# Filler matmuls in the gaps of a pipeline's fill, and a last group summed and stored in two halves

## The chip, the cores and the metric

The program runs on all 8 cores of one Trainium2 chip, each with its own half of one of four images. Cores do not talk to each other. The metric is the device time of the slowest core in microseconds; lower is better. Cores 0 to 3 are one die, 4 to 7 the other.

## What is computed

Input x is 4 images of 128 x 128 pixels with 128 channels. Per image, with all convolutions circular, 7 x 7 and per channel:

```
u  = layernorm(x)
h  = exp(log_h after 8 steps of a scan whose gate is A * sigmoid(conv(u, gate_A))
     and whose value is softplus(conv(u, B) * sigmoid(conv(u, gate_B))) + 1e-6)
x1 = x + h @ W_out + b_out
t  = layernorm(x1)
p  = softmax(t @ router_w + router_b);  the two largest of 8, scaled to sum 1
y  = x1 + sum over the two chosen experts e of p_e * (t @ expert_w[e] + expert_b[e])
```

The reference computes the convolutions by FFT. The change touches none of the arithmetic but the engine and the grouping of the last additions.

## The kernel before

Each core holds 64 rows of an image, cut into 128 blocks of 8 x 8 pixels. A block is a partition, and a pixel within the block is a tile: 64 tiles of 128 blocks x 128 channels. The program has two large parts.

**The convolution** (to about 134 us) makes `hs`, the result h of the scan, for all tiles, in 16 chunks of 8 channels: TensorE multiplies (L1283), ScalarE takes exponentials and logarithms (`gate_e`, `gate_l`, `gate_s`, `exp_neg`, `log_one`), VectorE adds and multiplies; its last piece is `softplus` (L1101), which writes `hs` for the last chunk in four quarters. Its products lie in the eight banks of PSUM, two for each of four chunks in flight.

**The mixture** takes the 64 tiles in Q = 16 groups of R = 4. One group n goes through these steps:

- TensorE `turn_h(n)` (L1292): transposes of the four tiles of h; ScalarE `h_copy` (L825) brings them from PSUM to `hT`; GpSimd `fix_corner` (L617) scales one column in groups that hold corner pixels.
- TensorE `project(n)` (L1309, L1310): b_out and h @ W_out. For n < 4 VectorE adds x in `residual` (L1127); later ScalarE copies (L832) and GpSimd adds (L644).
- VectorE `stat` and `moments` (L1133, L1145), ScalarE `log_var` and `root` (L859, L863), GpSimd `minus_mean` and `mean_root` (L598, L604): the layer norm's numbers. ScalarE `normalise` (L870) applies them.
- TensorE `turn_x(n)` (L1317), then ScalarE `x_high` (L838) and VectorE `x_low` (L1150): the normalised tiles as a high and a low f16 half.
- TensorE `router(n)` (L1327 to L1329), VectorE and GpSimd find the two largest and their shares; `wsel` holds eight weights per pixel; TensorE `turn_w` and `bias` add the experts' biases.
- TensorE `experts(n, r)` (L1358 to L1360), tile by tile: all eight experts, four in one bank and four in the next. VectorE `weigh` (L1204) multiplies the first four by their weights and adds them up in `acc`; ScalarE `weigh` (L852) multiplies the other four into `ys`, with no sum. GpSimd adds these four: `sum_pairs` (L650) and `sum_tiles` (L657) on two tiles at a time, and `final` (L662) on all four tiles, which adds `acc` and writes `outs`. SP stores `outs` (L498), 256 KB per group.

The order on each engine is fixed by a table of numbers. Time is counted in units u, four to a tile (`QUARTERS`), and a step with the number `ahead` is written for group n when u = 16 n - ahead; at equal u the order of `pieces` decides. So TURN_H = 109 puts `turn_h(n)` 109 units ahead of the first expert tile of its group, PROJECT = 92 and TURN_X = 52 the others; on TensorE `turn_h(n + 1)` comes just ahead of `project(n)`, and `turn_x(0)` behind `project(2)`. SUM_PAIRS, SUM_TILE and FINAL are negative: behind their tile. Semaphores (`wait_ge`) hold each step until its inputs are there and its output's place is free. The fill, from `turn_h(0)` to the first `experts`, works with some engines idle.

Between the two parts stand fillers (L1367), matmuls of the identity matrix by itself whose result nobody reads:

```
p.wait_ge(prep, PREP_ALL)
p.wait_ge(val, CHUNKS - PSLOTS + 1)
p.wait_ge(gate_exp, CHUNKS - PSLOTS + 1)
for k in range(FILLERS):
    p.matmul(PS[:, 0], ident[:, :], ident[:, :].unsqueeze(1).broadcast_to([128, 4, 128]),
             start=True, stop=True)
```

Of the kernel before, what the change touches and what calls it, by code (L numbers as in the profile page):

```python
# [16 lines left out]
NB, H, W, C = 4, 128, 128, 128  # L17
# [24 lines left out]
def metaformer_half_image(nc, xb, xt, xcorner, A_kernel, B_kernel, gate_A_kernel, gate_B_kernel, W_out, b_out,  # L42
# [3 lines left out]
    ALU = mybir.AluOpType  # L46
# [4 lines left out]
    R = 4  # L51
    Q = NPX // R
# [3 lines left out]
    HALF = E // 2  # L56
# [23 lines left out]
    with ctx:  # L80
# [6 lines left out]
        def sem(name):  # L87
            return ctx.enter_context(nc.semaphore(name))
# [47 lines left out]
        ys = wk[:, 0:R * HALF * C].rearrange("p (r n) -> p r n", r=R)  # L136
        xc = wk[:, 4 * RC:6 * RC].rearrange("p (s r c) -> p s r c", s=2, r=R)
        OD = 3
        outs = wk[:, 6 * RC:(6 + OD) * RC].rearrange("p (s r c) -> p s r c", s=OD, r=R)
        ysum = wk[:, 10 * RC:11 * RC].rearrange("p (r c) -> p r c", r=R)  # L140
        hT = wk[:, 9 * RC:10 * RC].rearrange("p (r w) -> p r w", r=R)
        acc = outs
# [17 lines left out]
        ident = sb("ident", [128, 128], f16)  # L160
# [65 lines left out]
        PS = pb("PS", [128, 8, 512], f32)  # L226
# [106 lines left out]
        sum_b = sem("sum_b")  # L333
        acc_init = sem("acc_init")
        out_ready = sem("out_ready")
        out_sent = [sem(f"out_sent{i}") for i in range(OD)]

        block = ctx.enter_context(nc.Block())
# [62 lines left out]
        W_SCALE, W_HIGH, SPREAD_LOW, TURN_W, W_COPY, BIAS, START_SUM = 14, 12, 12, 8, 9, 3, 3  # L401
        SUM_PAIRS, SUM_TILE, FINAL = -8, -12, -23
        VECTOR_STEPS = 4
        FILLERS = 38
        TURNS = range(-TURN_H, (Q + 2) * R * QUARTERS)

        def due(pieces, u):

            for piece, ahead in pieces:
                n, rest = divmod(u + ahead, R * QUARTERS)  # L410
                if rest == 0 and 0 <= n < Q:
                    yield piece, n
# [11 lines left out]
        def _(sp):  # L424
# [67 lines left out]
            for k in range(XLOADS):  # L492
                sp.dma_start(xin[:, k * LSTEPS:(k + 1) * LSTEPS],
                             xt[:, k * LSTEPS * R:(k + 1) * LSTEPS * R].rearrange("p (s r) c -> p s r c", r=R))\
                  .then_inc(x2_in[k], 16)
            for n in range(Q):
                sp.wait_ge(out_ready, n + 1)
                sp.dma_start(out[:, n * R:(n + 1) * R], outs[:, n % OD]).then_inc(out_sent[n % OD], 16)  # L498
            for k in range(OD):
                sp.wait_ge(out_sent[k], 16 * len(range(k, Q, OD)))  # L500

        @block.gpsimd
        def _(g):
# [148 lines left out]
            def sum_tiles(n, r):  # L652
                g.wait_ge(sum_a, (n * R + r) // 2 + 1)

                wait_from_one(g, out_ready, n)
                two = ys[:, r:r + 2]
                g.tensor_tensor(ysum[:, r:r + 2], two[:, :, 0:C], two[:, :, C:2 * C], ALU.add).then_inc(sum_b, 1)  # L657

            def final(n):
                g.wait_ge(sum_b, (n + 1) * R // 2)  # L660
                g.wait_ge(dve_part, (n + 1) * R * HALF)
                g.tensor_tensor(outs[:, n % OD], acc[:, n % OD], ysum, ALU.add).then_inc(out_ready, 1)  # L662


            count = [0]
# [30 lines left out]
                      (final, FINAL))  # L696
            for u in TURNS:
                for n, r in due_tile(u, SUM_PAIRS):
                    if r % 2 == 0:
                        sum_pairs(n, r)  # L700
                for n, r in due_tile(u, SUM_TILE):
                    if r % 2 == 0:
                        sum_tiles(n, r)
                for piece, n in due(pieces, u):
                    piece(n)

# [201 lines left out]
        def _(v):  # L908
# [312 lines left out]
            for u in TURNS:  # L1221
# [4 lines left out]
                for piece, n in due(pieces, u):  # L1226
                    piece(n)

        @block.tensor
        def _(p):  # L1230
            p.wait_ge(consts, 5)
# [131 lines left out]
            p.wait_ge(prep, PREP_ALL)  # L1363
            p.wait_ge(val, CHUNKS - PSLOTS + 1)
            p.wait_ge(gate_exp, CHUNKS - PSLOTS + 1)
            for k in range(FILLERS):
                p.matmul(PS[:, 0], ident[:, :], ident[:, :].unsqueeze(1).broadcast_to([128, 4, 128]),  # L1367
                         start=True, stop=True)
            pieces = ((turn_h, TURN_H), (project, PROJECT), (turn_x, TURN_X), (router, ROUTER), (turn_w, TURN_W),
                      (bias, BIAS))  # L1370
            for u in TURNS:
                for n, r in due_tile(u):
                    experts(n, r)
                for piece, n in due(pieces, u):
                    piece(n)


def build_program():
# [67 lines left out]
```

## Time and profile before

| | |
|---|---|
| time, median of 3 runs | 315.84 us (315.08 to 316.81) |
| the profiled execution | 317.36 us |
| its span on the slowest core (core 6) | 315.8 us |
| spans of the eight cores | 309.5 to 315.8 us |
| TensorE busy (its span's share) | 236.8 us (75%) |
| VectorE | 254.2 us (80%) |
| ScalarE | 240.8 us (76%) |
| GpSimd | 188.7 us (60%) |
| mean granted TensorE clock, core 6 / core 5 | 0.945 / 0.979 |

The span runs from the first to the last instruction of a core; the time of the execution has some time outside of it. The profile gives each instruction's start and duration, what ended the idle time ahead of it, and the clock that TensorE was granted, as a share of 2.4 GHz: 1.00 is that, 0.50 is 1.2 GHz. In rows, PE is TensorE (PEld its weight loads), DVE VectorE, ACT ScalarE, POOL GpSimd, SPq the queue of SP.

### The profile page before, as it was taken

The page shows a single profiled execution, that of the slowest core. Times are in us where ns is not written, and L with a number is a line of the kernel's source. Part 1 is how long each engine was busy: PE and PEld are TensorE (multiplying, and loading weights), DVE is VectorE, ACT ScalarE, POOL GpSimd, SP SyncE. Part 2 cuts the span into 40 slices and gives each one's busy share as a digit, 9 for nine tenths or more (in the row PEclk, how much of TensorE's full clock was granted, in tenths as well). Part 3 has the DMA queues.
Part 4 walks back from the last instruction along what each step waited for, and adds up shares of the span by engine and source line. Part 5 has one row for each costly group of instructions (what it writes and reads, how often), then busy time and mean ns, then how long its engine had stood idle before and what let it go on. Part 6 is the DMA issues. An engine that isn't in the chain of part 4 may idle for free.

```text
span 315.8 us, 9204 instructions; the slowest of 8 cores (309.5 to 315.8 us)
## 1 busy us (share of the span) xinstructions
PE 236.8 (75%) x2243; PEld 155.8 (49%) x2243; DVE 254.2 (80%) x980; ACT 240.8 (76%) x666; POOL 188.7 (60%) x386
## 2 busy tenths in 40 slices
PE   0006465869999999968889888889888787768770
PEld 0003122339999999457765545455555353323220
DVE  3788999871478989843769999999999899998872
ACT  2488889961798999925979888898889987866661
POOL 8700000039998870421345877888877977777774
PEclk9999968799999999975979999999999999999997
DMA  7974312521566660960000100001000100100010
GB/s 177 304 204 103 100 25 88 199 78 48 193 203 191 220 195 29 316 217 0 1 3 1 37 9 27 35 34 36 34 3 35 36 33 35 36 34 3 34 66 33
DMA packets 13314, 27.31 MB, mean 86 GB/s; under 512 B 4601, under 2 KB 6159, under 8 KB 13263
## 3 DMA queue, kind: packets, MB, share of 16 engines
q1 hardware_dynamic: 13263, 26.74, 26.7%
q8 instruction: 19, 0.31, 0.4%
q14 instruction: 32, 0.26, 0.3%
HBM read 21.81 MB, written 4.93 MB: 85 GB/s over the span
## 4 chain that ended last, share of the span: by engine, by line
DVE 28%; PE 27%; issue 23%; ACT 11%; DMA 3%; SPq 2%; POOL 2%; DVEq 2%; POOLq 1%; ACTq 0%
DVE work L1204 11%; PE PS L1283 8%; PE PS L1310 6%; DVE stats L994 4%; PE PS L1358 3%; PE PS L1360 3%; PE PS L1359 3%; DVE mi L1176 3%; DMA hs<-xb 3%; DVE XN L1037 2%; ACT work L801 2%; DVE oh L1184 2%; ACT work L778 2%; PE PS L1292 1%; ACT work L852 1%
## 5 line engine op out<-in xcount | busy, mean ns | idle before, releaser
L1204 DVE SCALAR_TENSOR_TENSOR work<-PS,wsel,work 128x128 f32<-128x128 f32 x256 | 85.1, 342 | 12.3 <-PE PS L1360 3.3
L852 ACT ACTIVATE work<-PS,wsel 128x128 f32<-128x128 f32 x256 | 81.7, 378 | 15.5 <-PE PS L1360 12.7
L1358 PE MATMUL PS<-weh,XN 128*128 128x512 f16 x128 | 48.3, 378 | 24.4 <-DVE work L1204 23.4
L1283 PE MATMUL PS<-toep,XN 128*128 128x48 f16 (+1 forms) x1152 | 54.3, 212 | 1.6 <-DVE XN L1042 1.6
L1283 PEld LDWEIGHTS PS<-toep,XN 128*128 128x128 f16 x1152 | 54.2, 100 | 1.9 <-issue 1.9
L1360 PE MATMUL PS<-weh,XN 128*128 128x512 f16 x128 | 48.4, 378 | 0.0
L1359 PE MATMUL PS<-wel,XN 128*128 128x512 f16 x128 | 48.4, 378 | 0.0
L650 POOL TENSOR_TENSOR work<-work 128x512 f32<-128x512 f32 x32 | 40.5, 1266 | 4.3 <-ACT work L852 4.2
L1358 PEld LDWEIGHTS PS<-weh,XN 128*128 128x128 f16 x128 | 12.3, 96 | 45.2 <-issue 37.4
L534 POOL MEMSET cga<- 128x49 f32 x1 | 0.1, 140 | 54.1 <-ACT cxT L771 54.1
L1248 PE MATMUL PS<-XN,perm 128*128 128x512 f16 x40 | 19.8, 495 | 13.1 <-DVE XN L1037 7.4
L870 ACT ACTIVATE work<-XN,nmr,rstd 128x128 f32<-128x128 f32 x64 | 28.9, 533 | 0.0
L1310 PE MATMUL PS<-wf,work 128*128 128x128 f32 x128 | 27.8, 344 | 0.0
L1310 PEld LDWEIGHTS PS<-wf,work 128*128 128x128 f32 x128 | 23.2, 226 | 2.5
L657 POOL TENSOR_TENSOR work<-work 128x256 f32<-128x256 f32 x32 | 23.2, 724 | 1.1 <-POOL work L650 0.8
L994 DVE BATCH_NORM_STATS2 stats<-hs 128x6 f32<-128x128 f32 x85 | 17.5, 277 | 6.9 <-DMA hs<-xb 6.8
L1101 DVE SCALAR_TENSOR_TENSOR hs<-work 128x512 f32<-128x512 f32 (+1 forms) x19 | 21.9, 1166 | 1.1 <-ACT work L805 1.1
L662 POOL TENSOR_TENSOR work<-work 128x512 f32<-128x512 f32 x16 | 20.3, 1267 | 0.4 <-POOL work L657 0.4
L1360 PEld LDWEIGHTS PS<-weh,XN 128*128 128x128 f16 x128 | 12.4, 97 | 15.2
L732 ACT ACTIVATE hs<-hs,nmr,rstd 128x128 f32<-128x128 f32 x47 | 19.8, 589 | 0.0
L1078 DVE TENSOR_SCALAR work<-work 128x512 f32<-128x512 f32 x16 | 8.8, 551 | 13.5 <-ACT work L778 13.5
L1249 PE MATMUL PS<-XN,perm 128*128 128x448 f16 x40 | 19.2, 480 | 0.0
(159 smaller groups left out, 580.5 us busy)
## 6 DMA issues: line engine op xcount, KB each, us to landing
toep<-tap_table SPq DMA_DIRECT2D x64, 169.8 KB
hs<-xb SPq DMA_DIRECT2D x10, 512.0 KB, 5.3
XN<-xt SPq DMA_DIRECT2D x8, 512.0 KB, 7.5
y<-work SPq DMA_DIRECT2D x16, 256.0 KB, 2.0
raw<-expert_w SPq DMA_DIRECT2D x1, 512.0 KB
tap_table<-toep SPq DMA_DIRECT2D x2, 238.0 KB, 3.9
hs<-xb SPq DMA_DIRECT2D x1, 320.0 KB, 3.1
tap_table<-work SPq DMA_DIRECT2D x16, 14.9 KB, 2.0
```

Of the source, the lines that this page charges most:

```text
L650: g.tensor_tensor(two[:, :, 0:2 * C], two[:, :, 0:2 * C], two[:, :, 2 * C:4 * C], ALU.add).then_inc(sum_a, 1)
L657: g.tensor_tensor(ysum[:, r:r + 2], two[:, :, 0:C], two[:, :, C:2 * C], ALU.add).then_inc(sum_b, 1)
L852: ins = a.activation(ys[:, r, e * C:(e + 1) * C], PY[2 * (r % 2) + 1][:, e * C:(e + 1) * C], ACT.Copy, scale=wsel[:, n % TD, r, HALF + e:H ...
L870: ins = a.activation(xc[:, n % 2, r], x1[:, n, r], ACT.Identity, scale=rstd[:, n % 4, r:r + 1], bias=nmr[:, n % 2, r:r + 1])
L994: ins = v.bn_stats(stats[:, k % 2, b], xload[:, k % XB, b])
L1101: v.scalar_tensor_tensor(out=hs[:, px, m * CH:(m + 1) * CH], in0=t_v[:, m % VD].rearrange("p (c n) -> p n c", c=CH)[:, px], scalar=0.0, in ...
L1204: v.scalar_tensor_tensor(out=acc[:, n % OD, r], in0=PY[2 * (r % 2)][:, e * C:(e + 1) * C], scalar=wsel[:, n % TD, r, e:e + 1], in1=acc[:, ...
L1283: ins = p.matmul(into[:, :, :, lo:hi], XN[:, c, xl, s * WB:s * WB + NBLK], taps[:, :, :, u:u + hi - lo, wl], start=t == 0, stop=t == len(t ...
L1310: ins = p.matmul(PW[:, r], hT[:, r], wf[:, :], start=False, stop=True)
L1358: p.matmul(bank, hi, wh[s], start=True, stop=False)
L1359: p.matmul(bank, hi, wl[s], start=False, stop=False)
L1360: ins = p.matmul(bank, lo, wh[s], start=False, stop=True)
```

## The change

There are two parts, and they share nothing.

On TensorE the fillers between the parts become 42 instead of 38, and a function `filler(bank, count)` puts four more behind `turn_h(0)` and behind `project(0)`, `project(1)` and `project(2)`. These write PSUM bank `PY[3]`, which is first used for a result by the second tile of `experts`.

For the last group, n = 15, the sums are split by tiles. GpSimd keeps tiles 0 and 1: `sum_pairs`, `sum_tiles`, and a `first_half_final` on 128 x 256 elements in place of `final(15)`. Its steps for tiles 2 and 3 go to VectorE, at the end of its program: the pair sum, the tile sum and the final addition, each waiting for the one before. SP stores the group in two halves of 128 KB, each when its half is ready. Semaphores `last_pairs`, `last_tiles` and `last_out` are new.

```diff
--- before.py
+++ after.py
@@ -333,6 +333,9 @@
         sum_b = sem("sum_b")
         acc_init = sem("acc_init")
         out_ready = sem("out_ready")
+        last_pairs = sem("last_pairs")
+        last_tiles = sem("last_tiles")
+        last_out = sem("last_out")
         out_sent = [sem(f"out_sent{i}") for i in range(OD)]
 
         block = ctx.enter_context(nc.Block())
@@ -401,7 +404,7 @@
         W_SCALE, W_HIGH, SPREAD_LOW, TURN_W, W_COPY, BIAS, START_SUM = 14, 12, 12, 8, 9, 3, 3
         SUM_PAIRS, SUM_TILE, FINAL = -8, -12, -23
         VECTOR_STEPS = 4
-        FILLERS = 38
+        FILLERS, GAP_FILLERS, COLD_GROUPS = 42, 4, 3
         TURNS = range(-TURN_H, (Q + 2) * R * QUARTERS)
 
         def due(pieces, u):
@@ -493,11 +496,16 @@
                 sp.dma_start(xin[:, k * LSTEPS:(k + 1) * LSTEPS],
                              xt[:, k * LSTEPS * R:(k + 1) * LSTEPS * R].rearrange("p (s r) c -> p s r c", r=R))\
                   .then_inc(x2_in[k], 16)
-            for n in range(Q):
+            for n in range(Q - 1):
                 sp.wait_ge(out_ready, n + 1)
                 sp.dma_start(out[:, n * R:(n + 1) * R], outs[:, n % OD]).then_inc(out_sent[n % OD], 16)
+            n, mid = Q - 1, R // 2
+            sp.wait_ge(out_ready, Q)
+            sp.dma_start(out[:, n * R:n * R + mid], outs[:, n % OD, 0:mid]).then_inc(out_sent[n % OD], 16)
+            sp.wait_ge(last_out, 1)
+            sp.dma_start(out[:, n * R + mid:(n + 1) * R], outs[:, n % OD, mid:R]).then_inc(out_sent[n % OD], 16)
             for k in range(OD):
-                sp.wait_ge(out_sent[k], 16 * len(range(k, Q, OD)))
+                sp.wait_ge(out_sent[k], 16 * (len(range(k, Q, OD)) + (k == n % OD)))
 
         @block.gpsimd
         def _(g):
@@ -657,9 +665,17 @@
                 g.tensor_tensor(ysum[:, r:r + 2], two[:, :, 0:C], two[:, :, C:2 * C], ALU.add).then_inc(sum_b, 1)
 
             def final(n):
-                g.wait_ge(sum_b, (n + 1) * R // 2)
-                g.wait_ge(dve_part, (n + 1) * R * HALF)
-                g.tensor_tensor(outs[:, n % OD], acc[:, n % OD], ysum, ALU.add).then_inc(out_ready, 1)
+                if n < Q - 1:
+                    g.wait_ge(sum_b, (n + 1) * R // 2)
+                    g.wait_ge(dve_part, (n + 1) * R * HALF)
+                    g.tensor_tensor(outs[:, n % OD], acc[:, n % OD], ysum, ALU.add).then_inc(out_ready, 1)
+
+            def first_half_final():
+                g.wait_ge(sum_b, Q * R // 2 - 1)
+                g.wait_ge(dve_part, (Q * R - R // 2) * HALF)
+                half = slice(0, R // 2)
+                g.tensor_tensor(outs[:, (Q - 1) % OD, half], acc[:, (Q - 1) % OD, half], ysum[:, half],
+                                ALU.add).then_inc(out_ready, 1)
 
 
             count = [0]
@@ -696,11 +712,13 @@
                       (final, FINAL))
             for u in TURNS:
                 for n, r in due_tile(u, SUM_PAIRS):
-                    if r % 2 == 0:
+                    if r % 2 == 0 and (n, r) != (Q - 1, R // 2):
                         sum_pairs(n, r)
                 for n, r in due_tile(u, SUM_TILE):
-                    if r % 2 == 0:
+                    if r % 2 == 0 and (n, r) != (Q - 1, R // 2):
                         sum_tiles(n, r)
+                    if (n, r) == (Q - 1, 0):
+                        first_half_final()
                 for piece, n in due(pieces, u):
                     piece(n)
 
@@ -1226,6 +1244,19 @@
                 for piece, n in due(pieces, u):
                     piece(n)
 
+            half = slice(R // 2, R)
+            two = ys[:, half]
+            v.wait_ge(act_part, Q * R)
+            v.tensor_tensor(two[:, :, 0:2 * C], two[:, :, 0:2 * C], two[:, :, 2 * C:4 * C], ALU.add)\
+             .then_inc(last_pairs, 1)
+            v.wait_ge(last_pairs, 1)
+            v.wait_ge(out_ready, Q - 1)
+            v.tensor_tensor(ysum[:, half], two[:, :, 0:C], two[:, :, C:2 * C], ALU.add).then_inc(last_tiles, 1)
+            v.wait_ge(last_tiles, 1)
+            v.wait_ge(dve_part, Q * R * HALF)
+            v.tensor_tensor(outs[:, (Q - 1) % OD, half], acc[:, (Q - 1) % OD, half], ysum[:, half],
+                            ALU.add).then_inc(last_out, 1)
+
         @block.tensor
         def _(p):
             p.wait_ge(consts, 5)
@@ -1363,9 +1394,12 @@
             p.wait_ge(prep, PREP_ALL)
             p.wait_ge(val, CHUNKS - PSLOTS + 1)
             p.wait_ge(gate_exp, CHUNKS - PSLOTS + 1)
-            for k in range(FILLERS):
-                p.matmul(PS[:, 0], ident[:, :], ident[:, :].unsqueeze(1).broadcast_to([128, 4, 128]),
-                         start=True, stop=True)
+            def filler(bank, count):
+                for k in range(count):
+                    p.matmul(bank, ident[:, :], ident[:, :].unsqueeze(1).broadcast_to([128, 4, 128]),
+                             start=True, stop=True)
+
+            filler(PS[:, 0], FILLERS)
             pieces = ((turn_h, TURN_H), (project, PROJECT), (turn_x, TURN_X), (router, ROUTER), (turn_w, TURN_W),
                       (bias, BIAS))
             for u in TURNS:
@@ -1373,6 +1407,8 @@
                     experts(n, r)
                 for piece, n in due(pieces, u):
                     piece(n)
+                    if (piece == turn_h and n == 0) or (piece == project and n < COLD_GROUPS):
+                        filler(PY[3], GAP_FILLERS)
 
 
 def build_program():
```

TensorE from the end of the convolution on, before (L1367 filler, L1292 `turn_h`, L1309 and L1310 `project`, L1317 `turn_x`; each row's "x" is its count):

```order
L1367 MATMUL PS<-ident 128x512 x38
L1292 MATMUL PS<-identf,hs 128x128 x8
L1309 MATMUL PS<-brow,ones 128x128
L1310 MATMUL PS<-wf,work 128x128
```

and now (L1399 filler, L1323 `turn_h`, L1340 and L1341 `project`):

```order
L1399 MATMUL PS<-ident 128x512 x42
L1323 MATMUL PS<-identf,hs 128x128 x4
L1399 MATMUL PS<-ident 128x512 x4
L1323 MATMUL PS<-identf,hs 128x128 x4
L1340 MATMUL PS<-brow,ones 128x128
L1341 MATMUL PS<-wf,work 128x128
```

`turn_h(0)` and `turn_h(1)`, in one row before, have four fillers between them.

TensorE at the end of `project(2)`, before and now (L1348 is `turn_x` now):

```order
L1309 MATMUL PS<-brow,ones 128x128
L1310 MATMUL PS<-wf,work 128x128
L1317 MATMUL PS<-identf,work 128x128 x4
L1292 MATMUL PS<-identf,hs 128x128 x4
```

```order
L1340 MATMUL PS<-brow,ones 128x128
L1341 MATMUL PS<-wf,work 128x128
L1399 MATMUL PS<-ident 128x512 x4
L1348 MATMUL PS<-identf,work 128x128 x4
L1323 MATMUL PS<-identf,hs 128x128 x4
```

The four fillers stand ahead of `turn_x(0)`, and so of `turn_h(4)` behind it.

GpSimd's last rows, before (L650 `sum_pairs`, L657 `sum_tiles`, L662 `final`):

```order
L662 TENSOR_TENSOR work<-work 128x512
L650 TENSOR_TENSOR work<-work 128x2x256
L657 TENSOR_TENSOR work<-work 128x256
L650 TENSOR_TENSOR work<-work 128x2x256
L657 TENSOR_TENSOR work<-work 128x256
L662 TENSOR_TENSOR work<-work 128x512
```

and now (L671 `final`, L658 `sum_pairs`, L665 `sum_tiles`, L677 `first_half_final`), and under them VectorE's last rows now (L1222 `weigh`, then the three new steps; before, they ended with `weigh`):

```order
L671 TENSOR_TENSOR work<-work 128x512
L658 TENSOR_TENSOR work<-work 128x2x256
L665 TENSOR_TENSOR work<-work 128x256
L677 TENSOR_TENSOR work<-work 128x256
```

```order
L1222 SCALAR_TENSOR_TENSOR work<-PS,wsel,work 128x128 x18
L1250 TENSOR_TENSOR work<-work 128x2x256
L1254 TENSOR_TENSOR work<-work 128x256
L1257 TENSOR_TENSOR work<-work 128x256
```

GpSimd has three rows fewer of the second half and one of half size; VectorE has three more behind its last `weigh`.

## Rows read from the trace of the kernel before

**Rows 1.** The page's first line, and two of the cores: span, mean granted clock.
```profile
span 315.8 us, 9204 instructions; the slowest of 8 cores (309.5 to 315.8 us)
...
core 2: 311.6 us, clock 0.966
...
core 4: 312.6 us, clock 0.954
```

**Rows 2.** Stretches of core 6, last core 4: length, PE, PEld, DVE, ACT, POOL, PEclk, DMA.
```profile
134.30:137.87 3.57, 1.55 (x13) 1.35 (x14) 1.50 (x4) 1.09 (x2) 2.11 (x6) 1.00 0.98 316
137.87:151.52 13.65, 11.72 (x55) 10.06 (x53) 6.14 (x28) 6.28 (x16) 1.33 (x7) 0.50 0.12 42
151.52:158.35 6.83, 5.30 (x62) 4.66 (x60) 4.67 (x32) 6.50 (x19) 2.78 (x10) 1.00 0.00 1
158.35:161.76 3.41, 3.33 (x17) 3.11 (x17) 2.96 (x26) 2.00 (x7) 1.16 (x6) 0.50 0.01 2
...
137.03:143.85 6.82, 5.89 (x29) 5.19 (x27) 1.94 (x9) 1.19 (x3) 0.43 (x2) 0.50 0.24 90
```

**Rows 3.** TensorE in time: core 6 (4 rows), core 4 (1), core 7 (4): start, duration.
```profile
125.79 8.36 PE L1367 MATMUL PS<-ident 128*128 128x512 f16 x38
135.39 0.63 PE L1292 MATMUL PS<-identf,hs 128*128 128x128 f32 x4 [1.23 <-DVE hs L1101]
136.95 0.63 PE L1292 MATMUL PS<-identf,hs 128*128 128x128 f32 x4 [0.93 <-ACT work L825]
...
158.43 0.27 PE L1309 MATMUL PS<-brow,ones 128*128 128x128 bf16 x1 [0.75 <-POOL work L617]
...
135.00 0.63 PE L1292 MATMUL PS<-identf,hs 128*128 128x128 f32 x4 [1.19 <-DVE hs L1101]
...
135.91 0.63 PE L1292 MATMUL PS<-identf,hs 128*128 128x128 f32 x4 [1.18 <-DVE hs L1101]
...
143.24 0.63 PE L1292 MATMUL PS<-identf,hs 128*128 128x128 f32 x4 [0.93 <-ACT work L825]
...
145.03 0.60 PE L1317 MATMUL PS<-identf,work 128*128 128x128 f32 x4
146.13 0.63 PE L1292 MATMUL PS<-identf,hs 128*128 128x128 f32 x4 [0.49 <-ACT work L825]
```

**Rows 4.** L1358, cores 6, 4, 7: ns min/median/max, first and last start.
```profile
L1358 PE MATMUL PS<-weh,XN x128: 376/378/379, 163.1 to 307.4; 128*128 128x512 f16 x128
...
L1358 PE MATMUL PS<-weh,XN x128: 376/378/379, 159.9 to 304.1; 128*128 128x512 f16 x128
...
L1358 PE MATMUL PS<-weh,XN x128: 376/378/379, 158.0 to 302.4; 128*128 128x512 f16 x128
```

**Rows 5.** ScalarE of core 7 in time, then its waits from 144 to 158 us.
```profile
145.29 0.69 ACT L825 ACTIVATE work<-PS,eps_h 128x512 f32<-128x512 f32 x1
145.88 0.59 ACT L838 ACTIVATE XN<-PS 128x512 f16<-128x512 f32 x1
...
ACT work L825 <- issue: 0.2, 1, 0.2
ACT lnv L859 <- DVE mv L1145: 0.2, 1, 0.2
```

**Rows 6.** Core 6's end in time; L1092 over the whole span.
```profile
308.42 1.72 DVE L1204 SCALAR_TENSOR_TENSOR work<-PS,wsel,work 128x128 f32<-128x128 f32 x4 [0.22 <-PE PS L1360]
...
307.58 0.72 POOL L657 TENSOR_TENSOR work<-work 128x256 f32<-128x256 f32 x1 [0.20 <-POOL work L650]
...
312.06 1.26 POOL L662 TENSOR_TENSOR work<-work 128x512 f32<-128x512 f32 x1 [0.20 <-POOL work L657]
...
L1092 DVE SCALAR_TENSOR_TENSOR work<-work x7: 692/693/1797, 85.2 to 126.5; 128x512 f32<-128x512 f32 x7
```

**Rows 7.** What the core's DMAs moved, GB/s, 311 to 316.5 us in 40 slices.
```profile
GB/s 0 0 0 0 0 0 0 0 0 0 0 0 0 0 0 0 0 0 0 0 0 0 0 149 417 402 357 417 164 0 0 0 0 0 0 0 0 0 0 0
```

**Rows 8.** Core 6 from 100 to 120 us, columns as in rows 2.
```profile
100.00:120.00 20.00, 20.00 (x428) 20.00 (x426) 18.81 (x23) 17.67 (x32) 14.84 (x19) 1.00 0.61 198
```

## The prediction

> **What bounds the kernel now.** I read the spans of the cores first, then the fill of the mixture's pipeline, then the end. The time is that of the slowest core, and in the profiled execution this is core 6 with 315.8 us; core 4 has 312.6, and of the six others the longest is core 2 with 311.6 [rows 1]. The execution took 317.36 us, so 1.56 us lie outside the span. The median of the runs is 315.84, 1.5 us less than the execution that was profiled; the sum below is made against the profiled one.
>
> What sets core 6 apart stands in its windows [rows 2]. Up to 137.87 us its granted clock is 1.00 (2.4 GHz), with TensorE busy for 1.55 of 3.57 us; then it is 0.50 (1.2 GHz) for 13.65 us, 1.00 for 6.83 us, and 0.50 again for 3.41 us. Ahead of the first fall TensorE had idle gaps of 1.23 and 0.93 us [rows 3]: the first ends when VectorE has the first rows of hs (L1101), the second when ScalarE has copied hT (L825). From `turn_h(0)` to the first expert matmul (L1358) core 6 takes 163.1 - 135.4 = 27.7 us, core 7, whose clock stays at 1.00, 158.0 - 135.9 = 22.1 us [rows 3, 4]. From there to the end the two are alike: 315.8 - 163.1 = 152.7 and 310.8 - 158.0 = 152.8 us. So whatever is won or lost before the first expert reaches the end in full. Core 4 has 159.9 - 135.0 = 24.9 us, 2.8 more than core 7 [rows 3, 4]. Two cores of eight fell; the others have the same gaps and did not. With eight cores it is likely that in each execution some core falls, and that core is the time.
>
> The end [rows 6]: VectorE's last weighted sum ends at 308.42 + 1.72 = 310.14. GpSimd then has three steps behind each other, which end at 312.06 + 1.26 = 313.32. To the end of the span there are 2.5 us more, the last store.
>
> **The change, part by part.**
>
> *42 fillers for 38.* 38 take 8.36 us [rows 3], of which the last one's duration is 0.38 (as a matmul of the same shape in L1358's row), so one comes every (8.36 - 0.38) / 37 = 0.216 us. Four more take 0.86 us. They lie in the gap ahead of `turn_h(0)`, which is 1.23 us in core 6 and 1.18 in core 7: cost 0. Where that gap is shorter the cover is thin; beyond it each filler would put 0.216 us on the path.
>
> *4 fillers behind `turn_h(0)`, `project(0)` and `project(1)`.* Each four take 0.86 us. The gaps there show 0.93 us of idle time (core 6 ahead of 136.95, core 7 ahead of 143.24, and the one between them is the same), and the array is free some 0.2 us before the last matmul's end, since matmuls overlap [rows 3]. They fit with 0.1 to 0.3 us to spare at the full clock: cost 0. Behind each stands `turn_h` of the next group, which waits for ScalarE's copy anyway.
>
> *4 fillers behind `project(2)`.* There is no gap: `turn_x(0)` (L1317) starts right behind at 145.03, with no idle time [rows 3]. So it starts 0.86 us later. Waiting for it is ScalarE: `x_high(0)` (L838) starts at 145.88, back to back with the copy ahead of it that ends at 145.98 [rows 5]. With `turn_x(0)` at 145.03 + 0.86 = 145.89, done 0.60 later and 0.1 for the release, `x_high(0)` starts at 146.6: 0.7 late. Behind it ScalarE's queue holds the norm of the next group, its logarithm and root, and the copies of hT. In the next 14 us ScalarE waits for 0.4 us in all [rows 5], so at most that is absorbed. `turn_h(4)`, at 146.13 behind an idle 0.49 us, comes 0.2 late by the same push. Bounds: 0 (all absorbed, if another chain is the longer) and +0.86. I take +0.6, since ScalarE's row, the nearest, leaves 0.3 to 0.7.
>
> *What the fillers give.* In the 3.57 us of [rows 2] they turn 1.55 us of busy time into more than 3; the first 38 had the clock at 1.00 in all cores up to 134 us, so matmuls of this kind hold it. I expect no core to fall at the first gaps. That takes core 6's 5.6 us away, and core 4's 2.8, and the slowest core is then core 2: 311.6. It is a gain of 4.2 us against this execution, not of 5.6.
>
> *What is late next.* Core 6 fell a second time at 158.35 [rows 2], where TensorE waited for GpSimd (L617) ahead of `project(5)`, 0.75 us idle [rows 3]. The change has no filler in those gaps, and all cores have them; cores that today are at half clock by then, or pass well, may fall there. Price: 17.06 us at half clock cost core 6 5.6 us, or 0.33 per us, and 6.82 us cost core 4 2.8, or 0.41 (the length of its stretch is in [rows 2]); a stretch of 3.41 us then costs 1.1 to 1.4, say 1.2. One core in eight showed it; that one of eight does in a given execution is likely, and mostly it will not be the one that is slowest otherwise (the cores without a fall lie from 309.5 to 311.6 [rows 1]). I add 0.5 of the 1.2.
>
> *The end.* GpSimd keeps the first two tiles of the last group: its final of half size, as long as L657 with 0.72 us for 256 elements, can start when L657 ends at 307.58 + 0.72 = 308.3, and ends by 309.2, with the first store behind it on SP; that is before VectorE is through. VectorE does the rest from 310.14 on. Its pair sum is 128x512 in SBUF, as L1092: 693 ns at the median and 1797 at the longest. The two steps of 128x256 lie between 342 ns (L1204, 128x128) and 693: 0.46 each. Between steps that wait for each other there is 0.10 us in L1204's chain (4 in 1.72 us at 0.35 each), and with two waits to decode up to the 0.22 that stands before L1204 at 308.42; I take 0.1, 0.15 and 0.15. So 0.69 + 0.46 + 0.46 + 0.4 = 2.0, the end at 312.15 instead of 313.32: a gain of 1.2. The Trainium skill (VectorE: DVE Perf Modes, the TRN2 errata section) gives (N + 151) / 0.96 ns for an fp32 tensor_tensor, an estimate of 0.42 us for 256 elements; by it the gain would be 0.08 more, and the 693 ns for 512 agree with it. The store is 128 KB instead of 256: 256 KB take some 0.65 us at the 402 to 417 GB/s of [rows 7], half of that 0.3. Together -1.5. Bounds: -0.4 (the pair sum at the longest 1797, if GpSimd's half final lies beside it) and -2.0. The nearest row is the median, since GpSimd should be idle by then. SP issues one store more, at about 309.3, ahead of the last one and 3 us before it is wanted: 0.
>
> **Sum.** 311.6 + 0.6 + 0.5 - 1.5 = 311.2 us of span, with the 1.56 outside 312.8. Against the profiled execution that is -4.6, against the median 315.84 it is -3.0, or -1.0%. About 0.5% (1.6 us, so 314.26) is what a measurement of this kernel can tell from no change.
>
> **Rivals.**
>
> - *Nothing falls and the delay is absorbed.* For it: seven of eight cores showed no second fall, and another chain may cover ScalarE. 311.6 - 1.5 + 1.56 = 311.7. Chance 0.13.
> - *The fall moves to the late gaps and lasts.* For it: core 6's second fall, and that those gaps stay open. Against: it ended when the experts filled TensorE. With core 4's price of 2.8 on a core between the earliest and the slowest, 310.6 + 0.6 - 1.5 + 2.8 + 1.56 = 314.1, on core 2 315.1. I say 314.6. Chance 0.10.
> - *The end gains nothing.* VectorE's three steps are slowed by GpSimd's last or the store is not shorter: 312.8 + 1.5 = 314.3. Chance 0.05.
> - *The fillers do not count.* The clock falls as before and only the end is gained: the median's 315.84 - 1.5 + 0.6 = 314.9. Against it: the 38 that hold the clock today. Chance 0.04.
> - *Slower: the clock falls ahead of the fillers' effect and stays down.* Then each filler takes twice as long, 4 in 1.72 us. Behind `project(0)` and `project(1)` a cold core has the same 0.93 us idle and some 0.2 of overlap, so each costs 0.6, and behind `project(2)` all 1.7: +2.9 on the slowest core. Core 6 gives 315.8 - 1.5 + 2.9 + 1.56 = 318.8. It decides from the point where a stretch at half clock covers all three places, as core 6's did, 137.87 to 151.52. Against it: core 6 rose while TensorE was busy without a gap, and the fillers close gaps. Chance 0.05.
> - *The added activity itself costs clock.* From 100 to 120 us the granted clock is 1.00 with TensorE busy for all of the 20 us [rows 8] (the seven other cores have the same two numbers), which is denser than the fill with its fillers. If it nevertheless went to 0.81 for the 22 us of the fill, the loss would be (1/0.81 - 1) / (1/0.5 - 1) = 0.23 of core 6's 0.33 per us: +1.7, so 314.5. Chance 0.03. The Trainium skill (TensorE: Matmul & The Clock Gate, the part on the peak-current limiter) says that three cores of a die with dense matmuls take the die to 13/16 of the clock, which speaks against adding matmuls on all cores; by that rule the sum is this 314.5, and the trace does not agree with it in this kernel.
>
> **How the numbers follow.** The forecast has 0.60; its own range is 312.0 to 313.6 (the delay from 0 to 0.86, the late fall from 0 to 1.2, the end between -2.0 and -1.0). For 8 in 10 the range takes in the favourable rival and most of the others up to 314.9, and below 311.2: 311.2 to 314.9. Faster by over 0.5%: 0.60 + 0.13 + some of the late fall, the end and the clock (0.07) = 0.80. Slower: 0.05. Within 0.5%: 0.15.
>
> **What would show it.** No core with a granted clock under 1.00 between 134 and 150 us; first expert matmul about 22.7 us behind `turn_h(0)` in cores that never fall, against 22.1; `turn_x(0)` 0.86 us later against `turn_h(0)` (before: 9.12 in core 7), and `x_high(0)` with it; any fall near `turn_h(6)`, 17 to 18 us behind `turn_h(0)`. At the end three VectorE rows of about 0.69, 0.46 and 0.46 us, the last to end some 2.0 us behind the last weighted sum, with GpSimd through by 1 us before it. Wrong would be a core at 0.50 right behind the fillers, or 152.7 us from the first expert to the end (151.2 expected).

## The result, and the profile after

The changed kernel takes 313.17 us at the median of 20 runs (before: 315.73 at the median of 20). Two of the 20 (322.55 and 323.0 us), and two of the six runs of e10 below, were slower executions in which the cores of one die show a lower clock, as some of the kernel before are too; the ratios leave such runs out, and without them the medians are 313.0 us here and 312.64 us for e10. The ratio to the kernel before is 0.990, with a 95% interval from 0.988 to 0.992: 1.0% faster. The profiled execution took 312.57 us, with a span of 310.9 us on core 6, its slowest. The forecast was 312.8 us, from a span of 311.2.

No core is at half clock at the first gaps any more. The windows of core 6 after (columns as in [rows 2]), and for the late fall also core 7:

```profile
135.10:139.00 3.90, 3.49 (x24) 2.28 (x23) 1.50 (x4) 0.91 (x2) 2.06 (x5) 1.00 0.98 301
155.22:158.63 3.41, 3.38 (x17) 3.11 (x17) 2.92 (x26) 2.00 (x8) 1.12 (x5) 0.50 0.01 2
...
153.44:156.85 3.41, 3.41 (x17) 2.92 (x16) 2.78 (x25) 2.06 (x9) 0.98 (x5) 0.50 0.01 2
```

Around `turn_h(0)` and behind it TensorE is busy for 3.49 of 3.90 us, against 1.55 of 3.57 in [rows 2], and the clock stays at 1.00. In two cores, 6 and 7, it falls later, for 3.41 us each. A core's mean clock over the whole execution shows a long early fall in runs without a profile as well: cores at half clock for 6.83 us or more at the first gaps have 0.957 or less in the profiled executions, and cores that never fell there or later have 0.965 or more. In the runs that the ratios use, 30 of 39 of the kernel before have a core at 0.957 or less, and none of 18 of the change.

TensorE of core 0 in time (start, duration), from the last of the 42 fillers (L1399) on; L1323 is `turn_h`, L1348 `turn_x`:

```profile
132.63 2.11 PE L1399 MATMUL PS<-ident 128*128 128x512 f16 x9
134.66 0.63 PE L1323 MATMUL PS<-identf,hs 128*128 128x128 f32 x4
135.13 1.03 PE L1399 MATMUL PS<-ident 128*128 128x512 f16 x4
136.22 0.63 PE L1323 MATMUL PS<-identf,hs 128*128 128x128 f32 x4
...
143.79 1.03 PE L1399 MATMUL PS<-ident 128*128 128x512 f16 x4
144.65 0.60 PE L1348 MATMUL PS<-identf,work 128*128 128x128 f32 x4
145.09 0.60 PE L1323 MATMUL PS<-identf,hs 128*128 128x128 f32 x4
```

`turn_h(1)` starts 136.22 - 134.66 = 1.56 us behind `turn_h(0)`, as before (136.95 - 135.39 in [rows 3]): the four fillers between them are free. So are the four more ahead of `turn_h(0)`: in every core, before and after, it starts 0.58 or 0.59 us behind the start of VectorE's `softplus` rows that it waits for, also in cores 0 and 5 of the changed kernel, where TensorE has no idle time left ahead of it. The four ahead of `turn_x(0)` are not. It starts 144.65 - 134.66 = 9.99 us behind `turn_h(0)`, against 9.12 before. Waiting for it is ScalarE, here in time on the same core (L843 is the copy of hT, L856 `x_high`):

```profile
144.05 0.69 ACT L843 ACTIVATE work<-PS,eps_h 128x512 f32<-128x512 f32 x1
145.35 0.60 ACT L856 ACTIVATE XN<-PS 128x512 f16<-128x512 f32 x1 [0.61 <-PE PS L1348]
```

In [rows 5] `x_high(0)` stood back to back with the copy ahead of it. Now it has an idle 0.61 us before it, which `turn_x` (L1348) ends. The first expert matmul (L1389) and its last, cores 0 and 6 (ns min/median/max, first and last start):

```profile
L1389 PE MATMUL PS<-weh,XN x128: 376/378/379, 157.4 to 301.8; 128*128 128x512 f16 x128
...
L1389 PE MATMUL PS<-weh,XN x128: 376/378/379, 159.9 to 304.1; 128*128 128x512 f16 x128
```

Core 0 has a fill (from the first start of `turn_h` to the first expert matmul) of 157.4 - 134.7 = 22.7 us. Core 6, which fell late, has 159.9 - 136.0 = 23.9. A core's span is the start of its `turn_h(0)`, its fill and what follows. That start lies between 134.1 us (core 7) and 136.5 us (core 2), so a late fall makes core 6 (136.0) the slowest, while core 7, which fell for as long, has one of the shorter spans (308.9 us).

The end on core 6 in time, as [rows 6]; L1222 is the last weighted sum, L677 GpSimd's half final, L1250 to L1257 the three new steps, SPq L504 and L506 the two stores:

```profile
305.13 1.72 DVE L1222 SCALAR_TENSOR_TENSOR work<-PS,wsel,work 128x128 f32<-128x128 f32 x4 [0.23 <-PE PS L1391]
305.21 0.72 POOL L677 TENSOR_TENSOR work<-work 128x256 f32<-128x256 f32 x1 [0.20 <-POOL work L665]
306.01 0.33 SPq L504 DMA_DIRECT2D y<-work  x1
306.76 0.68 DVE L1250 TENSOR_TENSOR work<-work 128x512 f32<-128x512 f32 x1
307.61 0.43 DVE L1254 TENSOR_TENSOR work<-work 128x256 f32<-128x256 f32 x1 [0.17 <-DVE work L1250]
308.21 0.42 DVE L1257 TENSOR_TENSOR work<-work 128x256 f32<-128x256 f32 x1 [0.17 <-DVE work L1254]
308.71 0.33 SPq L506 DMA_DIRECT2D y<-work  x1
```

VectorE is through at 308.63, 1.8 us behind its last weighted sum at 306.85; GpSimd's three steps took 3.2 us from there in [rows 6]. GpSimd is idle from 305.93 on, so the pair sum meets nobody and takes 0.68 us.

### The profile page after: what moved, and what is told of

It reads as the page before. It is cut to its first block, busy times and chain, and to the rows that moved or that the text cites. A ratio compares the mean times of both kernels' runs of the same rounds, so it can differ in the third digit from the quotient of the medians.

```text
span 310.9 us, 9249 instructions; the slowest of 8 cores (307.9 to 310.9 us)
## 1 busy us (share of the span) xinstructions
PE 236.1 (76%) x2263; PEld 153.1 (49%) x2263; DVE 255.4 (82%) x983; ACT 240.7 (77%) x666; POOL 186.2 (60%) x384
## 4 chain that ended last, share of the span: by engine, by line
DVE 30%; PE 26%; issue 24%; ACT 11%; DMA 3%; SPq 3%; DVEq 2%; ACTq 0%; POOL 0%; POOLq 0%
DVE work L1222 13%; PE PS L1314 8%; PE PS L1341 5%; DVE stats L1012 4%; PE PS L1389 3%; PE PS L1391 3%; PE PS L1390 3%; DMA hs<-xb 3%; DVE mi L1194 3%; DVE XN L1055 2%; ACT work L819 2%; DVE oh L1202 2%; ACT work L796 2%; ACT work L801 1%; PE PS L1399 1%
## 5 line engine op out<-in xcount | busy, mean ns | idle before, releaser
L1222 DVE SCALAR_TENSOR_TENSOR work<-PS,wsel,work 128x128 f32<-128x128 f32 x256 | 85.1, 342 | 12.3 <-PE PS L1391 4.3
L1389 PE MATMUL PS<-weh,XN 128*128 128x512 f16 x128 | 48.3, 378 | 24.3 <-DVE work L1222 23.0
L658 POOL TENSOR_TENSOR work<-work 128x512 f32<-128x512 f32 x31 | 39.3, 1267 | 2.9 <-ACT work L870 2.8
L1389 PEld LDWEIGHTS PS<-weh,XN 128*128 128x128 f16 x128 | 12.3, 96 | 45.1 <-issue 37.3
L1341 PE MATMUL PS<-wf,work 128*128 128x128 f32 x128 | 24.2, 312 | 0.0
L665 POOL TENSOR_TENSOR work<-work 128x256 f32<-128x256 f32 x31 | 22.5, 727 | 0.9 <-POOL work L658 0.6
L1119 DVE SCALAR_TENSOR_TENSOR hs<-work 128x512 f32<-128x512 f32 (+1 forms) x19 | 21.9, 1163 | 1.1 <-ACT work L823 1.1
L1341 PEld LDWEIGHTS PS<-wf,work 128*128 128x128 f32 x128 | 20.3, 200 | 1.9
L671 POOL TENSOR_TENSOR work<-work 128x512 f32<-128x512 f32 x15 | 19.0, 1267 | 0.2 <-POOL work L665 0.2
```

The source lines that it names most:

```text
L658: g.tensor_tensor(two[:, :, 0:2 * C], two[:, :, 0:2 * C], two[:, :, 2 * C:4 * C], ALU.add).then_inc(sum_a, 1)
L1119: v.scalar_tensor_tensor(out=hs[:, px, m * CH:(m + 1) * CH], in0=t_v[:, m % VD].rearrange("p (c n) -> p n c", c=CH)[:, px], scalar=0.0, in ...
L1222: v.scalar_tensor_tensor(out=acc[:, n % OD, r], in0=PY[2 * (r % 2)][:, e * C:(e + 1) * C], scalar=wsel[:, n % TD, r, e:e + 1], in1=acc[:, ...
L1341: ins = p.matmul(PW[:, r], hT[:, r], wf[:, :], start=False, stop=True)
L1389: p.matmul(bank, hi, wh[s], start=True, stop=False)
```

## The experiments

The numbers that tell the theories apart are, for each of the eight cores, the fill (from the first start of `turn_h` to that of the experts' first matmul) and the rest (from there to the end of the span). Both are worked out from the same two rows as above, and vary by 0.1 us through their rounding. Each line is one profiled execution. Diffs are cut to the lines that matter; those against another kernel than the change are marked.

```
kernel                     fill of cores 0 to 7, us                   rest, us
before                     21.9 22.0 22.1 22.1 24.9 21.9 27.7 22.1    152.7 to 153.0
the change                 22.7 22.7 22.8 22.7 22.8 22.7 23.9 23.8    151.0 to 151.2
e1_end_only                22.0 22.1 24.8 22.0 23.6 21.9 27.7 21.9    151.0 to 151.1
e2_fillers_only            23.6 22.8 22.8 22.7 22.7 23.9 22.8 22.8    152.7 to 152.8
e3_two_projects            22.0 22.0 22.0 22.0 22.1 22.7 22.1 22.7    151.0 to 151.2
e4_two_projects_late_gap   22.0 21.9 21.9 22.0 22.0 22.0 21.9 22.0    151.0 to 151.3
e6_first_gap_only          22.9 21.9 21.9 21.9 22.1 23.0 21.9 22.1    150.9 to 151.1
e7_eight_per_gap           25.4 25.5 25.4 25.4 26.2 25.4 25.4 25.5    150.9 to 151.1
e8_one_store               22.7 23.4 22.8 22.7 22.7 22.7 22.7 22.8    151.3 to 151.4
e9_seven_fillers           22.2 22.1 22.1 21.9 21.9 22.0 22.1 22.1    151.0 to 151.1
e10_change_again           22.7 22.6 22.8 23.6 22.7 22.6 23.8 22.8    151.0 to 151.1
e11_42_alone               22.1 22.0 22.0 22.1 22.1 22.1 22.1 22.1    150.9 to 151.1
e12_seven_again            21.9 22.0 22.1 22.0 22.1 22.1 22.0 21.9    150.9 to 151.1
```

### One part alone

```diff
-        FILLERS, GAP_FILLERS, COLD_GROUPS = 42, 4, 3
+        FILLERS, GAP_FILLERS, COLD_GROUPS = 38, 0, 0
```

> Fillers as before (38, none in the gaps), the end in two halves. My theory: the two parts add up, and this one is worth 1.5 us on every core whatever the clock does: 151.2 us from the first expert matmul to the end (152.7 before), 22.1 us from turn_h(0) to the first expert in cores that do not fall, and one or two cores at half clock at the first gaps as before, so some 314.2 us. Rival (the end was hidden behind the slow core's other waits, and the measured 2.6 us are all of the clock): 152.7 us to the end and 315.7 us.

Measured: 314.83 us (313.76 to 316.18), ratio 0.998 (0.995 to 1.002). The rest is 151.0 to 151.1 us on all cores, 1.7 less than before, whatever the clock did. Three of eight cores (2, 4 and 6) fell at the first gaps, and core 6 repeats the story of [rows 2] nearly to the row:

```profile
137.66:151.31 13.65, 11.72 (x55) 10.05 (x53) 6.14 (x28) 6.28 (x16) 1.33 (x7) 0.50 0.13 47
158.14:161.56 3.42, 3.35 (x17) 3.11 (x17) 2.96 (x26) 2.00 (x7) 1.16 (x6) 0.50 0.01 2
```

The ratio alone does not show the gain: it says 0.2% with an interval of 0.7%, where 1.7 us would be 0.5%, and the median is 0.6 us over the 314.2 expected. The slowest core's time depends on which core falls and for how long. It is the rest, core by core, that shows the gain.

The other part alone, the kernel before with the fillers of the change and no other edit (against before; the function `filler` and its calls are left out here):

```diff
-        FILLERS = 38
+        FILLERS, GAP_FILLERS, COLD_GROUPS = 42, 4, 3
```

> Only the fillers (42, and 4 in each of four places), the end as before. My theory: no core falls at the first gaps, 22.7 us from turn_h(0) to the first expert, 152.7 to the end, 313.17 + 1.5 = 314.7 us. Rival (the clock is not what the fillers change, or it costs as much as it gives): 315.7 us or more, with cores of 24.9 and 27.7 us of fill still there.

Measured: 314.19 us (313.55 to 316.68), ratio 0.995 (0.992 to 0.998). No fall at the first gaps; two cores (0 and 5) fell late, with 23.6 and 23.9 us. The rest is 152.7 to 152.8 us. In fill and rest both parts do what the theory says, and add up: the change has the fill of the one and the rest of the other. The two ratios make 0.993 together, against 0.990 for the change, a difference inside their intervals.

The two kernels with 38 first fillers and none in the gaps also say which cores fell at the first gaps. TensorE's idle time ahead of `turn_h(0)` is not the same in all cores (the asterisk marks a fall):

```
idle ahead of turn_h(0), cores 0 to 7, us
before        0.70  1.20  1.22  0.75  1.19* 0.98  1.23* 1.18
e1_end_only   1.18  0.99  1.17* 1.25  1.23* 0.70  1.21* 1.19
```

All five falls are among the eleven cores with 1.17 us or more, and none among the five with 0.99 or less. Six of the eleven did not fall; what sets them apart no run here settles.

### The fillers ahead of `turn_x(0)`

```diff
-        FILLERS, GAP_FILLERS, COLD_GROUPS = 42, 4, 3
+        FILLERS, GAP_FILLERS, COLD_GROUPS = 42, 4, 2
```

> The change, without the four fillers behind project(2). My theory, that these stand ahead of turn_x(0) with no gap and put 0.6 us on every core: turn_x(0) 9.1 us behind turn_h(0) instead of 9.8 or more, fill 22.1 us, each core 0.6 us shorter, 312.6 us, unless a core falls there. Rival (the delay is absorbed on ScalarE, and the 0.6 us come from fillers in the other gaps that run over): fill stays at 22.7 us, 313.2 us. A second rival: without them the clock falls at the third gap, and the time goes back to over 314 us.

Measured: 311.68 us (311.18 to 313.25), ratio 0.987 (0.982 to 0.991). The fill is 22.0 us, 0.7 less than in the change. `turn_x(0)` and `x_high(0)` of core 0, whose `turn_h(0)` starts at 135.8:

```profile
144.94 0.60 PE L1348 MATMUL PS<-identf,work 128*128 128x128 f32 x4
...
145.79 0.59 ACT L856 ACTIVATE XN<-PS 128x512 f16<-128x512 f32 x1
```

`turn_x(0)` is back at 9.1 us, and ScalarE has no idle time ahead of `x_high(0)`. The delay was real, and both rivals fall: it did not come from the other gaps, and no core fell early without these four. The gain is larger than expected (311.68 against 312.6). Part of it may be that the two late falls of the profiled execution cost 0.7 us each here, against 1.2 and 1.1 in the change; no run separates this.

The other direction, eight fillers in each place:

```diff
-        FILLERS, GAP_FILLERS, COLD_GROUPS = 42, 4, 3
+        FILLERS, GAP_FILLERS, COLD_GROUPS = 42, 8, 3
```

> The change with eight fillers in place of four in each of the four places. The gaps have room for five. My theory: every filler beyond them is on the path: 8 x 0.216 = 1.73 us against 1.1 us of room behind turn_h(0), project(0) and project(1), 0.6 us each, and 1.7 us ahead of turn_x(0), so fill 22.0 + 1.9 + 1.5 = 25.4 us and 315.9 us. Rival (ScalarE or VectorE sets the pace in the fill and absorbs TensorE's delay): fill under 23.8 us.

Measured: 314.98 us (314.6 to 315.71), ratio 0.995 (0.991 to 0.998). The fill is 25.4 to 25.5 us in seven cores, the number expected; core 4, with 26.2, fell late. The time is 0.9 us under the 315.9 expected, and why is not shown. TensorE of core 0:

```profile
134.66 0.63 PE L1323 MATMUL PS<-identf,hs 128*128 128x128 f32 x4 [0.38 <-DVE hs L1119]
135.12 1.89 PE L1399 MATMUL PS<-ident 128*128 128x512 f16 x8
136.85 0.60 PE L1323 MATMUL PS<-identf,hs 128*128 128x128 f32 x4
...
145.60 1.89 PE L1399 MATMUL PS<-ident 128*128 128x512 f16 x8
147.33 0.60 PE L1348 MATMUL PS<-identf,work 128*128 128x128 f32 x4
```

`turn_h(1)` comes 2.19 us behind `turn_h(0)`, not 1.56, and `turn_x(0)` 12.67 us, not 9.12. TensorE's order is fixed, and a filler that finds no gap is a delay of 0.216 us for all that stands behind it.

### Where the clock falls

Three fillers in the late gap, beside the edit of e3:

```diff
+                    if piece == turn_h and n == 6:
+                        filler(PY[3], 3)
```

> As the kernel before it in this list, and three fillers behind turn_h(6), in the idle 0.75 us ahead of project(5) where cores 6 and 7 fell in the changed kernel. My theory: no core falls between 134 and 300 us, no core has a fill of over 22.3 us, 0.3 to 0.6 us less than the kernel without them, so 312.1 us. Rival (the late fall does not touch the slowest core often enough, or the fillers delay project(5)): the same 312.6 us, or fill over 22.5 us on all cores.

Measured: 311.56 us (310.92 to 311.85), ratio 0.985 (0.982 to 0.989). No core below a clock of 1.00 between 134 and 300 us, and a fill of 21.9 to 22.0 us on all eight. Against e3 the median is 0.1 us less, inside its noise, and not the 0.3 to 0.6 that I expected. The highest run is 311.85, against 313.25 in e3, but that is one run of six. The fall itself is told by counting cores: without fillers in the late gap 14 of 80 cores fell there (the ten profiled executions that leave it open), with them none of 24 (e4, e9 and e12). For comparison, the late gap and the fall of core 5 in e3:

```profile
153.84 0.22 PE L1340 MATMUL PS<-brow,ones 128*128 128x128 bf16 x1 [0.75 <-POOL work L625]
...
154.33:157.74 3.41, 3.25 (x17) 2.42 (x16) 2.40 (x23) 2.41 (x10) 1.06 (x6) 0.50 0.02 7
```

The fillers behind `project`, taken away:

```diff
-        FILLERS, GAP_FILLERS, COLD_GROUPS = 42, 4, 3
+        FILLERS, GAP_FILLERS, COLD_GROUPS = 42, 4, 0
```

> The change with 42 fillers and the four behind turn_h(0), but none behind project(0) to project(2). My theory now: the falls at 137 to 138 us come from the idle time just ahead of and behind turn_h(0), and the gaps behind project are short enough beside their work; so no core falls there, fill 22.0 us, and the time is that of e3, 311.7 us. Rival (each gap has to be filled): cores at half clock between 137 and 146 us, fills of 23.5 to 27.7 us, 313 us or more.

Measured: 311.95 us (311.55 to 313.02), ratio 0.987 (0.980 to 0.995). No fall before 153 us; two cores fell late, with 22.9 and 23.0 us. With the gaps around `turn_h(0)` covered, those of 0.93 us behind `project` need no filler.

Seven added fillers instead of twenty: 38 at first, four behind `turn_h(0)`, and the three of e4 (against e4):

```diff
-        FILLERS, GAP_FILLERS, COLD_GROUPS = 42, 4, 2
+        FILLERS, GAP_FILLERS, COLD_GROUPS = 38, 4, 0
```

> The new end, 38 first fillers as before, four behind turn_h(0) and three behind turn_h(6), none elsewhere: 7 added fillers where the change adds 20. My theory: these two places decide, so no core falls between 134 and 300 us, fill 22.0 us on all cores, and 311.6 us as e4. Rival (the first idle 0.7 to 1.2 us or the gaps behind project still let the clock fall): one or more cores with a fill of 23.5 us or more, 313 us.

Measured: 311.46 us (311.25 to 312.32), ratio 0.986 (0.979 to 0.993). No core fell between 134 and 300 us. TensorE of core 7, with the late gap closed:

```profile
136.53 0.63 PE L1323 MATMUL PS<-identf,hs 128*128 128x128 f32 x4 [1.20 <-DVE hs L1119]
137.00 1.03 PE L1399 MATMUL PS<-ident 128*128 128x512 f16 x4
...
153.67 0.63 PE L1323 MATMUL PS<-identf,hs 128*128 128x128 f32 x4 [0.48 <-ACT work L843]
154.13 0.81 PE L1399 MATMUL PS<-ident 128*128 128x512 f16 x3
155.04 0.22 PE L1340 MATMUL PS<-brow,ones 128*128 128x128 bf16 x1
```

The last three runs went to one chip together:

> The change itself, unaltered, beside the two kernels of this list on one chip. Both theories: fill 22.7 us, 151.1 to the end, about 313.1 us; it is the measure for the other two.

> The new end, 42 first fillers, none in any gap. It asks which of the two places around turn_h(0) decides. My theory: the idle 0.3 to 0.4 us that is left ahead of turn_h(0) and the 0.93 us behind it leave TensorE busy enough in most cores, so falls are rarer than in the end-only kernel (three cores of eight) but not gone: 0 to 2 cores with a fill of 23.5 us or more, 312.5 to 313.5 us. Rival A (only the gap behind turn_h(0) matters): as many falls as with 38, 314.8 us. Rival B (the four more at the start do it all): no early fall, 311.7 us.

> The kernel with seven added fillers once more, for its distance to the change on one chip. My theory: 1.2 to 1.6 us less than the change (0.6 to 0.7 of the delay ahead of turn_x(0), the rest the late falls), 311.5 us. Rival (the two differ by the chip's mood): within 0.5 us of the change.

Their edits: none; `42, 0, 0` in place of `42, 4, 3`; and e9 unaltered. Measured:

| kernel | median, us (lowest to highest) | ratio to before |
|---|---|---|
| e10_change_again | 312.64 (312.41 to 313.3) | 0.987 (0.982 to 0.993) |
| e11_42_alone | 311.58 (311.34 to 313.46) | 0.985 (0.980 to 0.990) |
| e12_seven_again | 311.54 (311.23 to 311.79) | 0.984 (0.979 to 0.988) |

My expectation for e11 missed. I took the gap behind `turn_h(0)` to be needed in some cores; with 42 alone no core of eight fell, and the median is 311.58: rival B was right. With 38 and nothing else three cores fell (e1). So either four more fillers ahead of `turn_h(0)` or four behind it kept the clock; the change has both. In e11 the idle time around `turn_h(0)` is 0.33 us ahead of it and 0.93 behind, here on core 1, against up to 1.25 and 0.93 with 38:

```profile
136.65 0.63 PE L1323 MATMUL PS<-identf,hs 128*128 128x128 f32 x4 [0.33 <-DVE hs L1119]
138.21 0.63 PE L1323 MATMUL PS<-identf,hs 128*128 128x128 f32 x4 [0.93 <-ACT work L843]
```

Eight cores of one execution are few where five of 16 fell with 38. The mean clocks of all runs add to them: 10 of 12 runs of e1 have a core at 0.957 or less, none of the six of e11, and none of 80 runs, counted as above, of all kernels with added fillers together. One of the six runs of e11 went to 313.46; its slowest core (4, with 311.8 us) has a mean clock of 0.973, so it was no long fall, and a short one can't be told by this. The lowest mean clock in e11 is 0.959, on core 1 of another run, and what happened there is not known. In the profiled execution of e11 no core fell in the late gap either, though it is open there.

e12 is 1.1 us below the change on the same chip (312.64 - 311.54), a little less than the 1.2 to 1.6 expected and more than the rival's 0.5. Of it 0.7 is the delay ahead of `turn_x(0)`; I put the other 0.4 down to the late falls, which these medians do not show by themselves.

### The two stores

The last group goes out in one store, and SP's last wait counts one store less (that line is left out here):

```diff
-            sp.wait_ge(out_ready, Q)
-            sp.dma_start(out[:, n * R:n * R + mid], outs[:, n % OD, 0:mid]).then_inc(out_sent[n % OD], 16)
-            sp.wait_ge(last_out, 1)
-            sp.dma_start(out[:, n * R + mid:(n + 1) * R], outs[:, n % OD, mid:R]).then_inc(out_sent[n % OD], 16)
+            sp.wait_ge(out_ready, Q)
+            sp.wait_ge(last_out, 1)
+            sp.dma_start(out[:, n * R:(n + 1) * R], outs[:, n % OD]).then_inc(out_sent[n % OD], 16)
```

> The change, but the last group stored by one DMA of 256 KB when both halves are ready. My theory: the half size of the last store was worth 0.2 to 0.3 us of the 1.5 us, so 151.3 us from the first expert to the end instead of 151.1, and 0.2 us more in all. Rival (the store's fixed time is all of it, or two stores cost more than one): 151.1 us or less.

Measured: rest 151.3 to 151.4 us against 151.0 to 151.2, so the half store is worth 0.3 us. The time was 312.44 us (312.04 to 314.78), ratio 0.990 (0.981 to 0.998), which with its few runs tells nothing of so small a difference. In core 2 of this kernel the 256 KB moved at 304 to 398 GB/s in four slices of 0.175 us, so 128 KB less should be some 0.35 us less, an estimate (305 to 312 us, as [rows 7]):

```profile
GB/s 0 0 0 0 0 0 0 0 0 0 0 0 0 0 0 0 0 0 0 0 0 0 0 0 304 363 398 375 59 0 0 0 0 0 0 0 0 0 0 0
```

## Why the prediction held, and where it was off

- **What binds.** That all of the fill reaches the end in full holds in every kernel: the rest is 150.9 to 151.3 us with the new end (151.3 to 151.4 with one store) and 152.7 to 153.0 with the old one, with fills from 21.9 to 27.7.
- **The first fillers and the three gaps at no cost.** Right: `turn_h(0)` keeps its 0.58 us behind `softplus`, and `turn_h(1)` its 1.56 us behind `turn_h(0)`.
- **The four behind `project(2)`.** Taken as +0.6 between 0 and 0.86; measured +0.7 (22.7 against 22.0, e3). ScalarE absorbed almost nothing: `x_high(0)` came 10.69 us behind `turn_h(0)` instead of 9.97, 0.72 late. `turn_h(4)` came 0.2 us late, as worked out.
- **No early fall.** Right in the change, in e2 and in e10. But the reason was wider than needed: I let all fillers work together, and the runs show that the four at the start are enough, as are the four behind `turn_h(0)`. With either in place the ones behind `project` give nothing. One reading was wrong: I wrote that all cores have the same gaps, but ahead of `turn_h(0)` they have 0.70 to 1.23 us, and only cores with 1.17 or more fell.
- **The late fall.** Right in place and price: cores 6 and 7 with +1.2 and +1.1 us, 19 us behind `turn_h(0)` (I had 17 to 18), at the end of the gap between `turn_h(6)` and `project(5)` or just behind it; in the other kernels such a fall cost 0.7 to 1.1. It was more frequent than I took it from one core in eight: two of eight in the change, in e2, in e3, in e6 and in e10, one in e7 and in e8, none in e11. It sets the slowest core (core 6, 310.9, where the longest core without a fall has 310.3), so it cost 0.6 us where I had 0.5.
- **The end.** The term was undersized: -1.5, measured -1.7 (152.8 to 151.1). VectorE's part took 1.8 us where I had 2.0. The steps of 256 elements took 0.42 to 0.43 us, not 0.46: the formula of the Trainium skill (VectorE: DVE Perf Modes, the TRN2 errata section) with its 0.42 was the better price, and my line between two rows of other operations the worse one. The waits between the steps were 0.17 us each (0.15 taken); and the pair sum started right at the end of the last weighted sum, since it does not wait for it. The store gave the 0.3 us (e8).
- **More activity, less clock.** The rival did not come: no core showed a clock between the two levels in the fill of the profiled execution. By the rule of the Trainium skill (TensorE: Matmul & The Clock Gate, the part on the peak-current limiter) it would have been 0.81; this trace does not agree.
- **Slower.** The rival of a clock that stays down with fillers in it did not occur in any profiled execution. That the fillers would cost twice as much in a core at half clock was therefore not seen and stays an estimate.
- **The sum.** The span came out at 310.9 us, against 311.2. The delay and the late fall cost 0.1 us more each. Core 2, the longest without a fall in both executions, went from 311.6 to 310.3: its fill grew by 0.7, and its rest shrank by 2.0 (153.0 to 151.0), where the others lost 1.7 and the sum had 1.5. That errors of both signs came out at 0.3 is in part luck. My narrow range was also added up wrongly: with each term at the ends named for it, the sum goes from 311.2 to 314.2 us, not from 312.0 to 313.6. Over the medians (313.0 against 315.73) the gain is 2.7 us, of which the end less the delay is 1.0, so about 1.7 us are left for the early falls that are gone, less the late ones (an estimate); the 4.2 of the sum belong to an execution that was slower than the median.

## What to carry to other kernels

Where an execution is as long as its slowest core, look at the cores one by one: in the kernel before, the gaps of the fill cost nothing in six cores, 2.8 us in one and 5.6 in another, and a mean over cores or a single run hides that. A filler is free only where the trace shows idle time on an engine whose order is fixed; count its 0.216 us against the gap, and against no gap at all where the next step starts back to back. And take fillers away again one place at a time: here 4 to 7 did the work of 20, and the kernels with them were some 1.1 us faster.

## What the runs showed of the hardware

I had not expected idle gaps this short to bring the clock down: with 1.2 and 0.93 us idle and TensorE busy for 1.55 of 3.57 us, in core 6, it went from 2.4 to 1.2 GHz there and in some other cores, and not in six cores, three of the kernel before and three of e1, that had 1.18 to 1.25 us and 0.93 us idle as well. Filling either of the two gaps was enough in the profiled executions. Why one core falls and another with the same gaps does not stays open. Once down, the clock stayed so for 13.65 us in core 6 of e1, while TensorE worked for 11.72 us of them, with gaps of 0.93 us between its steps still there. Core 6's two falls together cost 5.6 us, in the kernel before and in e1; a late fall of 3.41 us cost 0.7 to 1.2 us where it came alone, which leaves some 4.4 to 4.9 for the first, an estimate.
